# 32-row score tiles, v spread by DMAs, normalising on ScalarE, and one pair of head groups with keys on partitions

## The chip, the core and the metric

One core of a Trainium2 chip runs the whole program. Its engines work side by side, each through its own list of instructions in order, and wait for each other through semaphores: TensorE (PE, matrix products into PSUM; PEld are its weight loads), VectorE (DVE), ScalarE (ACT), GpSimd (POOL) and the DMA queues (SP issues nearly all of them here). PSUM has eight banks of 128 partitions by 512 float32. The metric is the device time of one execution in microseconds (us).

## The reference

Input x is (32 sequences, 32 tokens, 128 features), with one conditioning vector of 128 features for each sequence. Two transformer blocks follow each other, layer 0 and layer 1, both of this form, in float32:

```
shift, scale, gate (twice) = split(silu(c) @ W_ada + b_ada, 6)
h = layernorm(x) * (1 + scale) + shift
q, k, v = h @ Wq, h @ Wk, h @ Wv          # 16 heads of 8 channels; layer 1 adds biases
A = softmax(q k^T * const) over the 32 keys of the sequence
x = x + gate * ((A v) @ Wo + bo)
h = layernorm(x) * (1 + scale2) + shift2
x = x + gate2 * (gelu(h @ W1 + b1) @ W2 + b2)   # 512 hidden features in layer 0, 256 in layer 1
```

## The kernel before, in words

The 1,024 tokens are 8 tiles of 128 (4 sequences each), taken as 4 **chunks** of two tiles (256 tokens). Each chunk goes through about 30 **steps** per layer, and a table, `PLACES`, gives every step of every chunk a number; sorting by it gives one list, and each engine runs its own steps in that order. Nothing is decided at run time.

One chunk in one layer:

- `stat`, `aggr` (DVE): mean and variance of each token; `rstd` (POOL): add epsilon (L377), then power -0.5 (L382); `hat`: (x - mean) * rstd, on DVE (L528), but on POOL for the second normalisation of layer 0 (L397).
- `turn_hat` (PE transposes), `mod` (DVE, L540), `shift` (POOL, L404): features on partitions, scaled and shifted.
- `k`, `q`, `v` (PE, L684, L694). ScalarE then takes k four times, once per head within a group with the other heads masked to zero (`mask_k`, L427), q four times, once per group of four heads with the other groups zero (`copy_q`, L437), and v into a block-diagonal store in four pieces of 32 partitions (`copy_v`, L451).
- Heads are worked in two **pairs** of groups. `scores` (PE, L710): 16 products per pair, contraction over all 128 rows, each writing 32 query rows by 128 columns. Then `max` (DVE, L549), `sub` (DVE, L554, out of PSUM), `exp` (ACT, L458) and `turn` (DVE, L562), which transposes 32x32 blocks so that keys lie on partitions.
- `pv` (PE, L725): 32 products with v, a column of ones beside v giving the row sums; `inv`, `norm`, `fold` (DVE), `proj` (PE, L746), `gate` (DVE, L611), `turn_gate` (PE), `res` (DVE, L620). Layer 1 has `turn_rows` (PE, L734) and `rows` (DVE, L601) ahead of `proj`.
- The second half: normalise again, `ff1` (PE, L757), `gelu` (ACT, L466), `ff2` (PE, L765), `gate`, `turn_gate`, `res`. In layer 1 SP then stores the chunk.

PSUM banks before: two (`lin`) that k, q, v and ff1 take in turn, one for each chunk (`vecb`) for everything else, two (`scb`) for scores.

Of the kernel before, what the change touches and what calls it, by code (L numbers as in the profile page):

```python
# [12 lines left out]
P = 128  # L40
# [4 lines left out]
GROUPS = 4  # L45
# [29 lines left out]
B_Q, B_K = BIAS0 + 22, BIAS0 + 23  # L75
# [4 lines left out]
W_ADA, W_Q, W_K, W_V = 0, 6 * P, 7 * P, 8 * P  # L80
# [12 lines left out]
        "stat": ((5.0, 5.28, 6.52, 8.33), (27.82, 35.81, 40.31, 44.6)),  # L93
        "aggr": ((5.11, 5.59, 7.82, 8.53), (28.36, 35.96, 41.05, 44.71)),
        "cond": ((5.26,), (7.86,)),
        "rstd": ((6.11, 7.35, 8.1, 9.59), (28.46, 36.4, 41.77, 45.83)),
        "hat": ((7.1, 9.33, 8.58, 9.86), (29.47, 36.58, 41.92, 48.97)),
        "ada": ((7.45,), (9.75,)),
        "turn_hat": ((7.48, 10.28, 10.83, 11.26), (30.99, 39.07, 44.31, 49.8)),
        "mod": ((8.2, 11.2, 11.53, 11.54), (32.66, 40.15, 44.32, 50.33)),  # L100
        "shift": ((8.38, 12.19, 12.56, 13.81), (32.94, 40.28, 44.81, 51.26)),
        "k": ((8.4, 14.12, 18.07, 24.34),),
        "q": ((9.67, 13.02, 19.59, 21.64),),
        "mask_k": ((11.22, 15.61, 19.42, 26.97),),
# [22 lines left out]
    {
        "stat": ((43.01, 48.32, 55.73, 63.17), (73.7, 86.14, 84.66, 88.77)),
        "aggr": ((43.99, 48.34, 56.08, 64.42), (80.56, 86.16, 85.8, 89.55)),
        "cond": ((11.3,), (13.2,)),  # L130
        "rstd": ((44.4, 49.73, 56.85, 64.54), (81.41, 87.51, 86.38, 90.87)),
        "hat": ((44.76, 50.32, 57.33, 65.88), (82.01, 87.99, 87.31, 91.02)),
        "ada": ((11.97,), (14.04,)),
        "turn_hat": ((46.23, 50.47, 58.71, 66.14), (83.2, 88.11, 88.01, 91.96)),
        "mod": ((46.51, 51.98, 59.05, 66.7), (83.59, 90.32, 88.05, 92.03)),
        "shift": ((46.54, 52.47, 61.2, 68.06), (84.69, 92.34, 88.32, 94.1)),
        "k": ((47.6, 58.04, 62.0, 68.54),),
        "q": ((51.38, 55.86, 61.39, 68.82),),
        "mask_k": ((48.55, 59.71, 66.26, 69.58),),
        "copy_q": ((52.7, 57.34, 63.09, 70.48),),  # L140
        "scores": ((57.8, 62.21, 67.82, 73.12), (58.59, 64.49, 70.5, 74.58)),
        "max": ((58.93, 64.17, 68.37, 74.2), (59.67, 65.47, 70.75, 76.47)),
        "v": ((49.97, 74.68, 65.28, 71.69),),
        "sub": ((59.04, 65.08, 70.19, 77.08), (60.04, 66.04, 72.14, 77.38)),
        "copy_v": ((49.99, 74.72, 68.1, 74.29),),
        "exp": ((59.38, 67.17, 72.74, 77.36), (62.71, 68.65, 73.81, 77.64)),
        "turn": ((62.73, 69.95, 73.33, 78.2), (63.0, 70.6, 75.98, 78.51)),
        "pv": ((64.75, 76.22, 76.04, 78.52),),
        "inv": ((67.64, 79.12, 77.83, 80.78),),
        "norm": ((67.95, 79.83, 78.57, 81.09),),  # L150
        "fold": ((68.84, 80.57, 79.27, 83.22),),
        "proj": ((70.82, 82.52, 81.36, 86.63),),
        "gate": ((71.18, 83.62, 83.58, 86.69), (89.69, 96.03, 92.08, 97.27)),
        "turn_gate": ((72.59, 84.04, 83.85, 87.36), (90.75, 97.2, 93.55, 98.22)),
# [659 lines left out]
```

## Time and profile before

| | |
|---|---|
| device time, 3 runs | 105.72 us median (105.36 to 107.33) |
| profiled execution | span 104.2 us from first to last instruction; its own device time is not listed apart, and the median lies 1.5 us above its span |
| PE / DVE / ACT / POOL busy | 85.2 / 80.2 / 64.2 / 33.4 us |
| first scores of layer 0 / of layer 1 | 14.9 us / 58.7 us |
| last `turn` of layer 0 / of layer 1 ends | 36.9 us / 81.8 us |
| last `res` ends | 102.1 us |

The five times in the lower rows cut the span into five stretches: entry, attention of layer 0, mostly MLP of layer 0, attention of layer 1, and the end. Chunks overlap, so each stretch also holds steps of other kinds. Busy times of engines in one stretch may add to more than its length, since engines run side by side; an engine that is busy for nearly a whole stretch is the first suspect for its length.

### The profile page before, as it was taken

The page shows a single profiled execution, that of the slowest core. Times are in us where ns is not written, and L with a number is a line of the kernel's source. Part 1 is how long each engine was busy: PE and PEld are TensorE (multiplying, and loading weights), DVE is VectorE, ACT ScalarE, POOL GpSimd, SP SyncE. Part 2 cuts the span into 40 slices and gives each one's busy share as a digit, 9 for nine tenths or more (in the row PEclk, how much of TensorE's full clock was granted, in tenths as well). Part 3 has the DMA queues.
Part 4 walks back from the last instruction along what each step waited for, and adds up shares of the span by engine and source line. Part 5 has one row for each costly group of instructions (what it writes and reads, how often), then busy time and mean ns, then how long its engine had stood idle before and what let it go on. Part 6 is the DMA issues. An engine that isn't in the chain of part 4 may idle for free.

```text
span 104.2 us, 3370 instructions
## 1 busy us (share of the span) xinstructions
PE 85.2 (82%) x1330; PEld 65.0 (62%) x1330; DVE 80.2 (77%) x230; ACT 64.2 (62%) x142; POOL 33.4 (32%) x75
## 2 busy tenths in 40 slices
PE   6977899979688869999579998968795479669980
PEld 6967787657465555785357675955585346356650
DVE  5788927999999598598231497999999997978441
ACT  5100799998958973244888899998999500303510
POOL 7549540000053225778640202032000032545200
PEclk9999999999999999999999999999999966999999
DMA  2997000000000000000000000000000000000112
GB/s 63 363 293 301 28 9 0 0 6 0 6 0 3 6 0 6 0 0 3 0 0 0 6 0 0 6 0 0 9 6 0 6 0 0 0 0 0 57 50 101
DMA packets 2175, 3.47 MB, mean 33 GB/s; under 512 B 240, under 2 KB 1648, under 8 KB 2160
## 3 DMA queue, kind: packets, MB, share of 16 engines
q1 hardware_dynamic: 2016, 3.15, 8.8%
q8 instruction: 11, 0.18, 0.7%
q10 hardware_dynamic: 144, 0.11, 0.3%
q14 instruction: 4, 0.03, 0.1%
HBM read 2.73 MB, written 0.52 MB: 31 GB/s over the span
## 4 chain that ended last, share of the span: by engine, by line
PE 36%; DVE 33%; issue 12%; ACT 7%; POOL 7%; DMA 3%; POOLq 0%; DVEq 0%; ACTq 0%
PE vecb L765 9%; PE lin L757 8%; DVE row_max L549 7%; DVE probs_T L562 6%; PE vecb L668 6%; DVE probs L554 5%; POOL rstd L382 5%; ACT v_own L451 4%; PE scb L710 4%; DMA vec<-vectors_dram 3%; PE vecb L746 3%; DVE gated L611 3%; PE lin L684 2%; DVE x_tok L620 2%; DVE att L578 2%
## 5 line engine op out<-in xcount | busy, mean ns | idle before, releaser
L466 ACT ACTIVATE hidden<-lin,vec 128x256 f32<-128x256 f32 x24 | 10.9, 474 | 21.6 <-PE lin L757 21.6
L377 POOL TENSOR_SCALAR var_eps<-mean_var 128x2 f32<-128x2 f32 x16 | 3.6, 225 | 45.5 <-DVE mean_var L517 43.4
L710 PE MATMUL scb<-kT_mask,qT_group 128*32 128x128 f32 x512 | 16.8, 275 | 1.0 <-ACT kT_mask L427 0.6
L710 PEld LDWEIGHTS scb<-kT_mask,qT_group 128*32 128x32 f32 x512 | 13.4, 109 | 4.2 <-issue 2.2
L404 POOL TENSOR_TENSOR x_mod<-x_mod,ada 128x256 f32<-128x256 f32 x16 | 9.7, 614 | 15.3 <-DVE x_mod L540 15.3
L757 PE MATMUL lin<-x_mod,w 128*128 128x256 f32 x48 | 13.8, 400 | 0.7 <-ACT kT_mask L427 0.7
L451 ACT ACTIVATE v_own<-lin 32x256 f32<-32x256 f32 x32 | 12.6, 392 | 0.6 <-PE lin L694 0.3
L611 DVE SCALAR_TENSOR_TENSOR gated<-vecb,vec,ada 128x256 f32<-128x256 f32 x16 | 7.5, 472 | 5.9 <-PE vecb L765 5.5
L382 POOL TENSOR_TENSOR rstd<-var_eps,half_neg 128x2 f32<-128x2 f32 x16 | 11.6, 726 | 1.0
L549 DVE TENSOR_REDUCE row_max<-scb 128x16 f32<-128x512 f32 x16 | 10.7, 672 | 1.5 <-PE scb L710 1.5
L562 DVE STREAM_TRANSPOSE probs_T<-probs 128x512 f32<-128x512 f32 x16 | 11.0, 697 | 1.2 <-ACT probs L458 1.2
L765 PE MATMUL vecb<-hidden,w 128*128 128x256 f32 x48 | 11.6, 381 | 0.0
L458 ACT ACTIVATE probs<-probs 128x512 f32<-128x512 f32 x16 | 10.1, 645 | 2.3 <-DVE probs L554 2.0
L684 PE MATMUL lin<-x_mod,w 128*128 128x256 f32 x32 | 10.3, 412 | 1.1 <-ACT v_own L451 0.6
L528 DVE TENSOR_SCALAR x_hat<-x_tok,mean_var,rstd 128x128 f32<-128x128 f32 x24 | 7.7, 368 | 4.4 <-POOL rstd L382 4.3
L554 DVE TENSOR_TENSOR probs<-scb,row_max 128x512 f32<-128x512 f32 x16 | 10.6, 675 | 0.2
L427 ACT ACTIVATE kT_mask<-lin,vec 128x256 f32<-128x256 f32 x16 | 6.3, 497 | 7.0 <-PE lin L684 6.9
L725 PE MATMUL vecb<-v_own,probs_T 128*32 128x36 f32 x512 | 6.3, 201 | 4.3 <-issue 2.6
L757 PEld LDWEIGHTS lin<-x_mod,w 128*128 128x128 f32 x48 | 7.9, 189 | 3.1 <-ACT kT_mask L427 0.9
L668 PE MATMUL vecb<-vec,x_hat 128*128 128x128 f32 x32 | 6.5, 292 | 4.0 <-DVE x_hat L528 2.3
L765 PEld LDWEIGHTS vecb<-hidden,w 128*128 128x128 f32 x48 | 8.7, 190 | 1.2 <-issue 0.2
L725 PEld LDWEIGHTS vecb<-v_own,probs_T 128*32 128x32 f32 x512 | 5.6, 110 | 6.1 <-issue 6.1
(52 smaller groups left out, 137.6 us busy)
## 6 DMA issues: line engine op xcount, KB each, us to landing
w<-weights_dram SPq DMA_DIRECT2D x2, 384.0 KB, 5.2
w<-weights_dram SPq DMA_DIRECT2D x1, 576.0 KB, 6.1
x_tok<-x_dram SPq DMA_DIRECT2D x4, 128.0 KB, 3.5
out_dram<-x_tok SPq DMA_DIRECT2D x4, 128.0 KB, 1.7
w<-weights_dram SPq DMA_DIRECT2D x2, 192.0 KB, 5.2
w<-weights_dram SPq DMA_DIRECT2D x1, 320.0 KB, 7.0
vec<-vectors_dram ACTq DMA_DIRECT2D x1, 104.0 KB, 3.2
```

The source lines that it names most:

```text
L382: pool.tensor_tensor(rstd[:, c], var_eps[:, c], half_neg[:], ALU.pow).then_inc(rstd_ready, 1)
L451: last = act.activation(v_own[rows, c, :, :, b, 0:CH].rearrange("p t h c -> p (t h) c"), lin_bank(use)[rows, 0:CW].rearrange("p (n c) -> p ...
L466: act.activation(hidden[:, c, f], lin_bank(use)[:, 0:CW], GELU[layer], bias=column(B_FF1[layer] + f)).then_inc(lin_taken, 1)
L549: dve.tensor_reduce(row_max[:, c, pair], score_columns(layer, c, pair), AX_X, ALU.max).then_inc(max_ready, 1)
L554: dve.tensor_tensor(probs[:, c, pair].rearrange("p (n k) -> p n k", k=SEQ), score_columns(layer, c, pair), row_max[:, c, pair].unsqueeze(2 ...
L562: dve.transpose(probs_T[:, c, pair], probs[:, c, pair]).then_inc(probs_turned, 1)
L668: last = pe.transpose(dst[:, P * t:P * (t + 1)], src(t), ident)
L684: pe.matmul(dst[:, 0:CW], w[layer][:, at:at + P], x_mod[:, c], start=True, stop=True).then_inc(lin_ready, 1)
L710: last = pe.matmul(bank[QUAD * b:QUAD * (b + 1), cols], qT_group[:, c, PAIR * pair + i, seq], kT_mask[:, c, :, seq], start=True, stop=True)
L725: last = pe.matmul(dst[QUAD * g:QUAD * (g + 1), t, :, h, :], probs_T[:, c, g // PAIR, q], v_own[:, c, tile, HPG * g + h], start=True, stop ...
L757: pe.matmul(dst[:, 0:CW], w[layer][:, at:at + P], x_mod[:, c], start=True, stop=True).then_inc(lin_ready, 1)
L765: last = pe.matmul(dst[:, 0:CW], w[layer][:, at:at + P], hidden[:, c, f], start=f == 0, stop=f == FF[layer] - 1)
```

## The change

What it does:

- **Scores in 32-row tiles.** Instead of four zero-padded copies of q contracted over 128 rows, one plain copy is kept, and a product contracts only the 32 rows of its group. The two groups of a pair write to two different banks. Each pair so takes a slot of two banks (`slots`, two of them), and the other four banks (`work`) are shared by all other products, each taking the bank whose reader comes first in the table.
- **Pair 0 has keys on partitions.** For it q is the masked operand and k the plain one, so the scores come out transposed. Its maximum is taken by a reduction that transposes 32x32 blocks on the way and negates. POOL multiplies that with an identity pattern (`diag`, 128x512), PE adds it to the scores in PSUM with 8 products against ones (`shifted`), and ScalarE's exponential writes `probs_T` straight from PSUM (`exp_turned`). Pair 0 so has no `sub` and no `turn`; pair 1 keeps both.
- **v by DMAs.** ScalarE copies v once (128 partitions), and four DMAs from SP's queue put it into the block-diagonal store (`move_v`).
- **Normalising on ScalarE**: `hat` is scale and bias of an ACT copy in all four normalisations; DVE negates the mean (`neg`), POOL multiplies it with rstd (`center`); epsilon comes in through an extra group in `aggr`.
- All numbers of `PLACES` are new.

Core of the diff:

```
-        "hat": ((7.1, 9.33, 8.58, 9.86), (29.47, 36.58, 41.92, 48.97)),
+        "hat": {0: (7.08, 8.15, 12.4, 15.33), 1: (26.21, 33.83, 35.46, 40.96)},
...
+BANKS = 4
+def banks():
+    place, held = {}, [None] * BANKS
+    for writer in SCHEDULE:
+        if writer[0] in READER:
+            n = min(range(BANKS), key=lambda b: SCHEDULE.index(reader(*held[b])) if held[b] else -1)
+            place[writer] = (n, held[n])
+            held[n] = writer
+    return place
...
-LIN_BANKS, SCORE_BANKS = 2, 2
-VEC_BANKS = 4 // CHUNKS
+SLOTS = 2
...
+            def move_v(layer, c, _):
+                sp.wait_ge(act_taken, act_nth("copy_v", layer, c))
+                for b in range(SEQ_PER_TILE):
+                    rows = slice(QUAD * b, QUAD * (b + 1))
+                    sp.dma_start(v_own[rows, c, b], v_tok[rows, c]).then_inc(v_moved[c], 16)
...
+            def diagonal(layer, c, pair):
+                pool.wait_ge(max_ready, nth("max", layer, c, pair))
+                eye = vec[:, EYE0:EYE0 + QUAD]
+                pool.tensor_tensor(diag[:, c].rearrange("p (n q) -> p n q", q=SEQ),
+                                   eye.unsqueeze(1).broadcast_to([P, PAIR * CT * HPG, SEQ]),
+                                   row_max[:, c, pair].unsqueeze(2).broadcast_to([P, PAIR * CT * HPG, SEQ]),
+                                   ALU.mult).then_inc(diag_ready, 1)
...
+            def hat(layer, c, part):
+                act.wait_ge(mean_ready, nth("center", layer, c, part))
+                for t in range(CT):
+                    last = act.activation(x_hat[:, c, t], x_tok[:, CT * c + t], ACT.Identity,
+                                          scale=rstd[:, c, t:t + 1], bias=mean_rstd[:, c, t:t + 1])
...
-                for g in range(GROUPS):
-                    last = act.activation(qT_group[:, c, g], lin_bank(use)[:, 0:CW], ACT.Identity,
-                                          scale=column(GROUP0 + g), bias=bq_mask[:, g:g + 1] if layer else 0.0)
+                act.activation(plain_T[:, c], bank_of("plain", layer, c)[:, 0:CW], ACT.Identity,
+                               bias=column(B_PLAIN) if layer else 0.0).then_inc(act_taken, 1)
...
+            def exp_turned(layer, c, pair):
+                act.wait_ge(shifted_ready, nth("shifted", layer, c, pair))
+                act.activation(probs_T[:, c, pair].rearrange("p (i n) -> p i n", i=PAIR), slot_of(layer, c, pair),
+                               ACT.Exp, scale=SCORE_SCALE[layer]).then_inc(turned_ready, 1)
...
+                if pair == TURNED:
+                    dve.tensor_reduce(row_max[:, c, pair].rearrange("p (i n) -> p i n", i=PAIR),
+                                      score_columns(layer, c, pair), AX_X, ALU.max,
+                                      apply_transpose=True, negate=True).then_inc(max_ready, 1)
...
+                for t in range(CT):
+                    for b in range(SEQ_PER_TILE):
+                        for i in range(PAIR):
+                            group = slice(QUAD * (PAIR * pair + i), QUAD * (PAIR * pair + i + 1))
+                            seq = slice(P * t + SEQ * b, P * t + SEQ * (b + 1))
+                            last = pe.matmul(dst[QUAD * b:QUAD * (b + 1), i, P * t:P * (t + 1)],
+                                             plain_T[group, c, seq], masked_T[group, c, :, seq],
+                                             start=t == 0, stop=True, skip_group_check=True)
...
+            def shifted(layer, c, pair):
+                pe.wait_ge(diag_ready, nth("diag", layer, c, pair))
+                dst = slot_of(layer, c, pair)
+                for i in range(PAIR):
+                    for b in range(SEQ_PER_TILE):
+                        rows = slice(QUAD * b, QUAD * (b + 1))
+                        last = pe.matmul(dst[rows, i], one_quad[rows], diag[rows, c, CW * i:CW * (i + 1)],
+                                         start=False, stop=True, skip_group_check=True)
+                last.then_inc(shifted_ready, 1)
```

Where the new order matters, first place: PE at the start of layer 0's attention. Before (`scb` are score banks, `lin` the banks of k, q and v):

```order
L684 MATMUL lin1<-x_mod,w0 128x256
L710 MATMUL scb0<-kT_mask,qT_group 32x128 x16
L694 MATMUL lin0<-w0,x_mod 128x128 x2
L710 MATMUL scb1<-kT_mask,qT_group 32x128 x16
L710 MATMUL scb0<-kT_mask,qT_group 32x128 x16
L684 MATMUL lin1<-x_mod,w0 128x256
L710 MATMUL scb1<-kT_mask,qT_group 32x128 x16
```

With the change (L688 `scores`, L701 `shifted`, L716 `pv`, L659 projections, L669 v):

```order
L688 MATMUL slot0<-masked_T,plain_T 32x128 x16
L659 MATMUL work1<-x_mod,w0 128x256
L643 MATMUL work0<-vec,x_hat 128x128 x2
L688 MATMUL slot1<-masked_T,plain_T 32x128 x16
L669 MATMUL work3<-w0,x_mod 128x128 x2
L701 MATMUL slot0<-diag,one_quad 32x256 x8
L688 MATMUL slot0<-masked_T,plain_T 32x128 x16
L659 MATMUL work2<-x_mod,w0 128x256
L643 MATMUL work1<-vec,x_hat 128x128 x2
L659 MATMUL work0<-x_mod,w0 128x256
L688 MATMUL slot1<-masked_T,plain_T 32x128 x16
L716 MATMUL work3<-v_own,probs_T 32x4x9 x32
```

In layer 0 pair 0 always takes slot 0 and pair 1 slot 1; `shifted` and the next chunk's pair 0 stand right behind each other and use the same slot.

Second place: PE at the end of layer 1's attention. Before (L725 `pv`, L734 `turn_rows`, L746 `proj`):

```order
L725 MATMUL vecb2<-v_own,probs_T 32x4x9 x32
L725 MATMUL vecb1<-v_own,probs_T 32x4x9 x32
L725 MATMUL vecb3<-v_own,probs_T 32x4x9 x32
L734 MATMUL vecb2<-vec,att_T 128x128 x2
L734 MATMUL vecb1<-vec,att_T 128x128 x2
```

With the change (L725 is now `turn_rows`, L737 `proj`):

```order
L737 MATMUL work2<-att_rows,w1 128x256
L716 MATMUL work1<-v_own,probs_T 32x4x9 x32
L643 MATMUL work3<-vec,gated 128x128 x2
L701 MATMUL slot1<-diag,one_quad 32x256 x8
L716 MATMUL work0<-v_own,probs_T 32x4x9 x32
```

Before, the `pv` of three chunks stand together at the end; now two chunks have passed `proj` there, and two remain.

Third place: ScalarE around the first scores. Before:

```order
L427 ACTIVATE kT_mask<-lin0,vec 128x256 x4
L437 ACTIVATE qT_group<-lin1,vec 128x256 x4
L437 ACTIVATE qT_group<-lin0,vec 128x256 x4
L427 ACTIVATE kT_mask<-lin1,vec 128x256 x4
L451 ACTIVATE v_own<-lin0 32x32x8 x4
```

With the change:

```order
L438 ACTIVATE masked_T<-work0,vec 128x256 x4
L444 ACTIVATE plain_T<-work1 128x256
L430 ACTIVATE x_hat<-x_tok,mean_rstd,rstd 128x128 x2
L450 ACTIVATE v_tok<-work3 128x32x8
L444 ACTIVATE plain_T<-work2 128x256
```

One copy of the plain operand stands where four stood, one copy of v where four stood, and the normalising copies (L430) are new on this engine.

## Rows read from the trace of the kernel before

**Rows 1.** The page: busy us of each engine, share of span, instructions.

```profile
PE 85.2 (82%) x1330; PEld 65.0 (62%) x1330; DVE 80.2 (77%) x230; ACT 64.2 (62%) x142; POOL 33.4 (32%) x75
```

**Rows 2.** Stretches: length, busy us (instructions) of each engine, granted PE clock, DMA.

```profile
0.00:14.94 14.94, 12.29 (x74) 11.04 (x74) 10.89 (x42) 5.49 (x14) 9.79 (x23) 1.00 0.53 183
14.94:36.90 21.96, 18.55 (x487) 13.97 (x486) 19.33 (x40) 19.54 (x47) 2.80 (x7) 1.00 0.01 3
36.90:58.70 21.80, 19.40 (x152) 14.08 (x152) 13.35 (x48) 12.90 (x29) 11.51 (x27) 1.00 0.00 1
58.70:81.83 23.13, 18.92 (x491) 14.71 (x490) 21.09 (x49) 22.22 (x47) 3.08 (x6) 1.00 0.01 3
81.83:102.10 20.27, 16.05 (x130) 11.15 (x130) 15.57 (x54) 4.10 (x9) 6.23 (x12) 0.92 0.05 15
```

**Rows 3.** The chain that ended last: share of the span by engine.

```profile
PE 36%; DVE 33%; issue 12%; ACT 7%; POOL 7%; DMA 3%; POOLq 0%; DVEq 0%; ACTq 0%
```

**Rows 4.** Groups by shape: busy us, mean ns of one, idle before and releasers.

```profile
L710 PE MATMUL scb<-kT_mask,qT_group 128*32 128x128 f32 x512 | 16.8, 275 | 1.0 <-ACT kT_mask L427 0.6 <-ACT qT_group L437 0.4
...
L451 ACT ACTIVATE v_own<-lin 32x256 f32<-32x256 f32 x32 | 12.6, 392 | 0.6 <-PE lin L694 0.3
...
L765 PE MATMUL vecb<-hidden,w 128*128 128x256 f32 x48 | 11.6, 381 | 0.0
...
L562 DVE STREAM_TRANSPOSE probs_T<-probs 128x512 f32<-128x512 f32 x16 | 11.0, 697 | 1.2 <-ACT probs L458 1.2
...
L549 DVE TENSOR_REDUCE row_max<-scb 128x16 f32<-128x512 f32 x16 | 10.7, 672 | 1.5 <-PE scb L710 1.5
...
L554 DVE TENSOR_TENSOR probs<-scb,row_max 128x512 f32<-128x512 f32 x16 | 10.6, 675 | 0.2
...
L458 ACT ACTIVATE probs<-probs 128x512 f32<-128x512 f32 x16 | 10.1, 645 | 2.3 <-DVE probs L554 2.0
...
L404 POOL TENSOR_TENSOR x_mod<-x_mod,ada 128x256 f32<-128x256 f32 x16 | 9.7, 614 | 15.3 <-DVE x_mod L540 15.3
...
L528 DVE TENSOR_SCALAR x_hat<-x_tok,mean_var,rstd 128x128 f32<-128x128 f32 x24 | 7.7, 368 | 4.4 <-POOL rstd L382 4.3
```

**Rows 5.** Timeline around the first scores: start us, length us, engine, line.

```profile
11.17 1.57 ACT L427 ACTIVATE kT_mask<-lin,vec 128x256 f32<-128x256 f32 x4 [6.95 <-PE lin L684]
...
12.61 3.04 ACT L437 ACTIVATE qT_group<-lin,vec 128x256 f32<-128x256 f32 x8
...
14.94 0.81 PEld L710 LDWEIGHTS scb<-kT_mask,qT_group 128*32 128x32 f32 x32 [0.33 <-issue]
14.94 1.08 PE L710 MATMUL scb<-kT_mask,qT_group 128*32 128x128 f32 x32
```

**Rows 6.** Timeline: VectorE hands x_mod to GpSimd.

```profile
41.39 0.42 DVE L540 TENSOR_TENSOR x_mod<-vecb,ada 128x256 f32<-128x256 f32 x1
...
41.90 0.61 POOL L404 TENSOR_TENSOR x_mod<-x_mod,ada 128x256 f32<-128x256 f32 x1 [1.10 <-DVE x_mod L540]
```

**Rows 7.** One stretch in layer 0's MLP, columns as in Rows 2.

```profile
50.00:55.00 5.00, 3.28 (x17) 2.35 (x17) 1.36 (x4) 4.46 (x11) 2.61 (x6) 1.00 0.00 0
```

**Rows 8.** Timeline: VectorE's x_hat beside GpSimd's x_mod.

```profile
94.91 0.61 POOL L404 TENSOR_TENSOR x_mod<-x_mod,ada 128x256 f32<-128x256 f32 x1
...
94.98 0.89 DVE L528 TENSOR_SCALAR x_hat<-x_tok,mean_var,rstd 128x128 f32<-128x128 f32 x2 [0.32 <-POOL rstd L382]
```

**Rows 9.** Stretches around the clock's fall, columns as in Rows 2.

```profile
78.00:84.00 6.00, 2.94 (x197) 2.32 (x196) 5.83 (x16) 4.01 (x7) 0.45 (x2) 1.00 0.01 3
84.00:88.00 4.00, 3.67 (x12) 2.49 (x13) 3.39 (x13) 0.00 (x0) 0.93 (x2) 0.57 0.00 0
```

**Rows 10.** One DMA issue on SP's queue, and the last step of the timeline.

```profile
1.16 0.42 SPq L344 DMA_DIRECT2D w<-weights_dram  x1
...
101.67 0.42 DVE L620 TENSOR_TENSOR x_tok<-x_tok,vecb 128x256 f32<-128x256 f32 x1 [0.27 <-PE vecb L668]
```

**Rows 11.** DMA issues of the page: queue, KB each, us from issue to landing.

```profile
out_dram<-x_tok SPq DMA_DIRECT2D x4, 128.0 KB, 1.7
```

More of the change, by code:

```diff
@@ L127 @@
-    {
[L128 to L154, printed above, removed]
-        "res": ((72.91, 85.13, 84.24, 88.4), (91.26, 97.51, 94.26, 98.57)),
-        "ff1": ((84.73, 92.79, 89.81, 94.25), (85.77, 93.18, 90.23, 94.47)),
-        "gelu": ((85.26, 93.59, 91.11, 94.84), (88.26, 94.46, 91.16, 95.56)),
-        "ff2": ((88.27, 95.05, 91.57, 96.57),),
-        "turn_rows": ((69.45, 81.12, 80.17, 84.03),),
-        "rows": ((70.23, 81.63, 80.83, 84.3),),
@@ L168, in schedule @@
                                        for layer in range(2) for kind, parts in PLACES[layer].items()
-                                       for part, places in enumerate(parts)
+                                       for part, places in parts.items()
                                        for chunk, at in enumerate(places))]
-LIN_READER = {"k": "mask_k", "q": "copy_q", "v": "copy_v", "ff1": "gelu"}
 SCHEDULE = schedule()
+READER = {"masked": "mask", "plain": "copy", "v": "copy_v", "ff1": "gelu", "cond": "ada", "turn_hat": "mod", "pv": "norm",
+          "turn_rows": "rows", "proj": "gate", "ff2": "gate", "turn_gate": "res"}
@@ L177, in nth, with nth_of @@
+ACT_READERS = ("mask", "copy", "copy_v", "gelu")
+DVE_READERS = ("ada", "mod", "norm", "rows", "gate")
+VEC_WRITERS = ("cond", "turn_hat", "pv", "turn_rows", "proj", "ff2", "turn_gate")
+LIN_WRITERS = ("masked", "plain", "v", "ff1")
 def nth(kind, layer, chunk, part=0):
+    return nth_of((kind,), kind, layer, chunk, part)
+def nth_of(kinds, kind, layer, chunk, part=0):
     at = SCHEDULE.index((kind, layer, chunk, part))
-    return sum(s[0] == kind for s in SCHEDULE[:at + 1])
-GPSIMD_NORMS = ((0, 1),)
@@ L214, in before @@
+BANK = banks()
 def before(layer, part):
@@ L472, in _ @@
+                act.activation(hidden[:, c, f], bank_of("ff1", layer, c, f)[:, 0:CW], GELU[layer],
+                               bias=column(B_FF1[layer] + f)).then_inc(act_taken, 1)
+            run({"hat": hat, "mask": mask, "copy": copy, "copy_v": copy_v, "exp": exp,
+                 "exp_turned": exp_turned, "gelu": gelu})
         @block.vector
@@ L712, in scores @@
[L712 to L719 removed]
+                pe.wait_ge(act_taken, max(act_nth("mask", layer, c), act_nth("copy", layer, c)))
```

551 lines of the change are left out of this document (270 added, 281 removed).

## The prediction

> **What bounds the kernel now.** I read the busy times first: PE 85.2 us and DVE 80.2 us of a span of 104.2 us, so no engine bounds the whole [rows 1]. The chain of waits says the same, PE 36%, DVE 33% [rows 3]. So I cut the span into five stretches [rows 2] and asked each for its own limit:
>
> - Entry, to the first scores at 14.94 us.
> - Attention of layer 0, 21.96 us: DVE 19.33, ACT 19.54, PE 18.55. Three engines at about 85%, with DVE's three passes per pair (maximum, subtraction, transposition) as the longest steps.
> - Mostly MLP of layer 0, 21.80 us: PE 19.40, so PE, with 2.40 us of gaps.
> - Attention of layer 1, 23.13 us: ACT 22.22 and DVE 21.09 are both full, PE has 18.92.
> - The end, 20.27 us: nothing is full but a chunk's own sequence of steps, and the PE clock is 0.92 on the mean.
>
> I work against the profiled execution, span 104.2 us, and add the 1.5 us by which the median of the runs shown, 105.72 us, lies above it.
>
> **The new operations, bounded.**
>
> *A pair's scores.* 16 pairs took 16.8 us, 1.05 us each, 0.066 us per product of 128 columns (L710) [rows 4]. An unpacked product of 256 columns took 11.6/24 = 0.48 us (L765) [rows 4], so 128 columns alone would be 0.24 us: four column tiles run almost fully side by side. With two row groups as well, eight could: 16 x 0.24/8 = 0.48 us. Bounds 0.48 and 1.05; I take 0.50, since the column tiles already overlap 3.6 times.
>
> The Trainium skill (TensorE: Matmul & The Clock Gate, Part 3) reports sixteen 32x32 tiles running 10.6 times as fast as one after another, which would put a pair nearer 0.5 than 1.05; no row here shows row tiles.
>
> *Adding the maximum (`shifted`).* 8 products of 256 columns. Four at a time with the overlap of L710: 8 x 0.48/3.6 = 1.07 us; none overlapping: 3.84 us. I take 1.0, because the four already differ in their column tile, which is the overlap the trace shows.
>
> *Transposing maximum.* The plain one takes 0.67 us, a transposition of the same size 0.70 (L549, L562) [rows 4]. Bounds 0.67 and 1.37; I take 0.67, since the transposition alone runs at the rate of the plain pass.
>
> *Diagonal on GpSimd.* 0.61 us for 256 columns of two operands (L404) [rows 4]; twice the columns is 0.61 to 1.23. I take 1.15.
>
> *Exponential out of PSUM*: as L458, 0.65 us. *Handoff between engines*: x_mod ended at 41.81 on DVE and started at 41.90 on GpSimd [rows 6]; I take 0.12 each.
>
> **The change, stretch by stretch.**
>
> *Entry: -1.7.* Before, ScalarE makes four masked copies from 11.17 (1.57 us) and four copies of q (8 in 3.04 us, 0.38 each), and PE starts the scores at 14.94 [rows 5]. Now four masked copies and one plain one: 11.17 + 1.57 + 0.38 = 13.1, with a handoff 13.2. The normalising chain ahead of it loses one small GpSimd step and gains another, and moves `hat` from DVE to ACT, two instructions for two: I take it as even, -0.2 to +0.4.
>
> *Attention of layer 0: -2.6.* DVE loses four subtractions and four transpositions, 4 x 1.37 = 5.5 us. ACT loses 3 of 4 plain copies and 3 of 4 copies of v per chunk (0.38 and 0.39 each), about 8 us, and gains a few `hat`. Neither bounds it any more. What comes instead is a loop: pair 0 of every chunk holds slot 0 from its scores to its exponential: 0.50 + 0.67 + 1.15 + 1.0 + 0.65 + five handoffs 0.60 = 4.57 us, four times 18.3. In PE's list `shifted` waits for the diagonal, and the next pair 0 right behind it for the exponential; two projections, a `turn_hat` and a `pv` are queued behind, and DVE and ACT wait for these. I put 1.1 us on that: 19.4 us. PE's own load agrees: 18.55 - 8 x 0.55 + 4 x 1.0 = 18.2 us.
>
> *MLP of layer 0: -2.4.* PE's products are the same; what goes is gaps. In five of these microseconds PE was busy 3.28 us, while ACT was busy 4.46 [rows 7] with masked copies and the four copies of v: PE waited for one of two banks that k, q, v and ff1 share. One copy of v for four (1.2 us less a chunk), and any of four banks, should take most of the 2.40 us. Bounds: 0 (the gaps come back at another wait) and -2.4; I take all of it, since the same work in a shorter list of copies leaves ACT half empty.
>
> *Attention of layer 1: -2.5.* DVE 21.09 - 5.5 = 15.6; ACT 22.22 - 8 = about 14 and four new `hat` pairs behind it. PE is left: 18.92 - 8 x 0.55 + 4 x 1.0 = 18.5, and at a busy share of 0.90, near that of the MLP stretch, 20.6 us.
>
> *The end: -3.5.* Between 84 and 88 us the granted clock was 0.57 on the mean, that is mostly 1.2 of 2.4 GHz, after six microseconds in which PE was busy 2.94 us; its 3.67 us there would take half at full clock: -1.8 [rows 9]. Then, `pv` of three chunks stood together at the end, and now two remain (second place in the order). DVE's 15.57 us there are three chunks' attention ends and four MLPs; I estimate one attention end as a ninth to a tenth: -1.7.
>
> *v by DMAs: 0.* Four issues of 0.42 us [rows 10] and 1.7 us to landing as for the stores [rows 11] make 3.4 us from ACT's copy to `pv`, where four ACT copies took 1.6. SP has nothing else queued in mid-kernel. At least one pair's loop of 4.6 us lies between v and `pv` in PE's list for every chunk, which covers it. Without cover it costs 1.8 a chunk.
>
> *GpSimd beside DVE: 0.* While GpSimd ran x_mod, DVE's two x_hat took 0.89 us where two take at most 0.74 (L528) [rows 4, 8]. Eight diagonals could so cost DVE eight times 0.2 to 1.15 us. DVE has 4 us of room per attention stretch, and the maxima read PSUM, so I put nothing.
>
> The Trainium skill (SBUF — State Buffer, "SBUF: two separate sides") says that DVE and GpSimd share one pair of ports as an exclusive lock for a whole instruction. It speaks against the diagonals; the trace agrees with a delay, of 0.15 us in that pair of rows.
>
> Sum: -1.7 - 2.6 - 2.4 - 2.5 - 3.5 = -12.7, so 104.2 - 12.7 = 91.5 of span, **93.0 us** of device time.
>
> **The rivals.**
>
> *Dearer loop (0.15).* Row tiles do not overlap (scores stay 1.05) and the transposing maximum costs both passes (1.37). The loop becomes 4.57 + 0.55 + 0.70 = 5.8: +5.0 in layer 0, and PE's 8 x 0.55 = +4.4 in layer 1: 102.4. One alone gives 97 to 98. For: no row shows either. Against: the overlap of column tiles.
>
> *The clock falls oftener (0.10).* It fell after a stretch in which PE was half busy [rows 9]. Shorter scores and waits for the diagonal thin PE out in both attention stretches. Two falls at 1.8, and the one at the end kept: 93.0 + 5.4 = 98.4. Against: my PE load there is 90%.
>
> *The adding products run one after another (0.04): slower.* `shifted` at 3.84 us instead of 1.0 adds 2.84 to each of eight loops, and to PE: 93.0 + 22.7 = 115.7. It decides from 2.9 us each, (107.8 - 93.0)/8 above 1.0. For: a product that adds to what PSUM holds, into banks that DVE has just read, occurs nowhere in this trace. Against: they lie in four column tiles, as L710.
>
> *The pieces of v come late (0.04): no change.* 1.8 us in each of eight `pv`, with the chunk's rest and PE's list behind: 93.0 + 14.4 = 107.4 at most, 104 to 107 if most of it shows. Against: the distance in the order.
>
> *Better (0.07).* PE's gaps close in the attention stretches too: two times 1.5 us, and the end loses one more: 89 or less.
>
> **The numbers.** The forecast has 0.60, between 90 and 96. The range 89 to 99 leaves out the better case below, and above the upper half of the dearer loop (0.05), the late v and the slow adding: 0.20. About 2% is what a measurement of this kernel can tell from no change, 103.6 to 107.8. Faster: 0.60 + 0.10 + 0.07 + 0.14 of the dearer loop = 0.91. Within 2%: the late v and 0.01 = 0.05. Slower: 0.04.
>
> **What would show it.** First scores at about 13.2 us. In layer 0 the start of pair 0's scores every 4.6 us, with PE waiting for POOL and then for ACT. A pair's scores at 0.5 us, `shifted` at 1.0, the diagonal at 1.15, the transposing maximum at 0.7. ACT below 15 us and DVE below 16 in layer 1's attention. The first scores of layer 1 at about 52 us, the last `res` about 89.4, and the clock at 1.0 near the end. I am wrong if PE's waits for POOL or for the pieces of v are long, if the loop is over 5.5 us, or if the end keeps its 20 us.

## The result, and the profile after

The changed kernel takes **102.39 us** (median of 4 runs, 101.36 to 103.02) beside 106.12 us of the kernel before on the same chip, a ratio of 0.970 with a 95% interval of 0.965 to 0.975: 3% faster. The forecast was 93.0 us, range 89 to 99. The sign is right, the size is not: 3.7 us came where 12.7 were forecast. Here and below a ratio leaves out runs more than 1.5% above the fastest of their kernel, a median does not. Below, the profiled execution, 102.1 us with a span of 100.3, is set against the stretches of [rows 2].

Busy times and the chain of waits by engine, to be read beside [rows 1, 3]:

```profile
PE 84.6 (84%) x1458; PEld 62.0 (62%) x1458; DVE 66.3 (66%) x207; ACT 57.7 (57%) x126; POOL 34.6 (35%) x65
...
PE 61%; ACT 22%; issue 7%; DVE 5%; POOL 2%; POOLq 1%
```

VectorE lost 14 us of work and left the chain (33% to 5%). TensorE lost nothing, has 128 product records more (the trace has two for each product, and as many weight loads), and its share of the chain rose from 36% to 61%.

The five stretches, cut at the same events as before (columns as in [rows 2]):

```profile
0.00:14.42 14.42, 11.92 (x72) 10.85 (x72) 7.83 (x37) 6.34 (x15) 7.17 (x19) 1.00 0.58 190
14.42:38.18 23.76, 19.36 (x549) 12.55 (x549) 16.74 (x36) 13.21 (x31) 6.84 (x9) 0.97 0.11 28
38.18:57.27 19.09, 18.74 (x149) 14.46 (x148) 11.27 (x45) 13.85 (x31) 6.78 (x14) 0.95 0.01 2
57.27:82.04 24.77, 21.88 (x567) 14.72 (x566) 19.55 (x51) 16.10 (x35) 8.70 (x13) 1.00 0.11 27
82.04:98.20 16.16, 12.72 (x124) 9.41 (x124) 10.95 (x40) 8.16 (x18) 5.12 (x10) 1.00 0.06 18
```

| stretch | forecast | measured |
|---|---|---|
| entry | -1.7 | -0.5 |
| attention, layer 0 | -2.6 | **+1.8** |
| MLP, layer 0 | -2.4 | -2.7 |
| attention, layer 1 | -2.5 | **+1.6** |
| end | -3.5 | -4.1 |

The MLP and the end did what was said (TensorE's gaps in the MLP stretch went from 2.40 to 0.35 us, and the granted clock of the end is 1.00, not 0.92). Both attention stretches became longer instead of shorter. Groups by shape, to be read beside [rows 4]:

```profile
L688 PE MATMUL slot<-masked_T,plain_T 32*32 32x128 f32 x512 | 10.6, 273 | 3.2 <-ACT probs_T L456 3.2
...
L402 POOL TENSOR_TENSOR diag<-vec,row_max 128x512 f32<-128x512 f32 x8 | 8.4, 1048 | 20.7 <-DVE row_max L534 20.7
...
L534 DVE TRANSPOSE_TENSOR_REDUCE row_max<-slot 128x16 f32<-128x512 f32 x8 | 5.7, 714 | 4.1 <-PE slot L688 4.1
...
L456 ACT ACTIVATE probs_T<-slot 128x512 f32<-128x512 f32 x8 | 4.8, 598 | 2.2 <-PE slot L701 2.1
```

So the new operations cost nearly what was put on them. The time is between them. This is the second turn of pair 0's loop in layer 0 (timeline: start, length, engine, line):

```profile
20.91 1.05 POOL L402 TENSOR_TENSOR diag<-vec,row_max 128x512 f32<-128x512 f32 x1 [3.30 <-DVE row_max L534]
...
21.23 0.67 PE L688 MATMUL slot<-masked_T,plain_T 32*32 32x128 f32 x32
...
21.83 0.77 PE L716 MATMUL work<-v_own,probs_T 128*32 128x36 f32 x64
...
22.53 0.71 PE L669 MATMUL work<-w,x_mod 128*128 128x128 f32 x4
...
23.17 1.07 PE L701 MATMUL slot<-diag,one_quad 32*32 32x256 f32 x16
...
24.30 0.60 ACT L456 ACTIVATE probs_T<-slot 128x512 f32<-128x512 f32 x1
```

The diagonal is ready at 21.96; `shifted` (L701) starts at 23.17, since scores of pair 1, a `pv` and a v stand ahead of it in TensorE's list. And this is the fourth turn:

```profile
31.98 0.69 PE L716 MATMUL work<-v_own,probs_T 128*32 128x36 f32 x55
34.92 0.29 PE L716 MATMUL work<-v_own,probs_T 128*32 128x36 f32 x9 [2.25 <-issue]
35.13 0.70 PE L737 MATMUL work<-att_T,w 128*128 128x256 f32 x2
35.67 0.38 PE L643 MATMUL work<-vec,x_hat 128*128 128x128 f32 x2
35.98 1.42 PE L701 MATMUL slot<-diag,one_quad 32*32 32x256 f32 x16
```

TensorE stops for 2.25 us between the 55th and the 56th of 64 records of one `pv`, where no semaphore stands ("issue": nothing that the profile shows). The diagonal had been ready since 33.51. Windows behind it (columns as in [rows 2]):

```profile
35.00:36.50 1.50, 1.50 (x25) 1.00 (x29) 1.24 (x4) 0.30 (x1) 0.00 (x0) 1.00 0.00 0
36.50:40.00 3.50, 3.50 (x19) 2.23 (x12) 1.81 (x6) 2.84 (x5) 0.61 (x1) 0.51 0.02 5
```

1.6 us after TensorE went on, its granted clock fell to 1.2 GHz for 3.4 us.

### The profile page after: what moved, and what is told of

Read it like the earlier page. It is cut to its first block, busy times and chain, and to the rows that moved or that the text cites. A ratio compares the mean times of both kernels' runs of the same rounds, so it can differ in the third digit from the quotient of the medians.

```text
span 100.3 us, 3565 instructions
## 1 busy us (share of the span) xinstructions
PE 84.6 (84%) x1458; PEld 62.0 (62%) x1458; DVE 66.3 (66%) x207; ACT 57.7 (57%) x126; POOL 34.6 (35%) x65
## 4 chain that ended last, share of the span: by engine, by line
PE 61%; ACT 22%; issue 7%; DVE 5%; POOL 2%; POOLq 1%
PE work L748 10%; PE slot L688 8%; PE work L756 7%; ACT masked_T L438 7%; PE work L659 6%; PE slot L701 6%; PE slot L625 5%; PE work L643 5%; PE work L716 5%; ACT x_hat L430 5%; ACT probs_T L456 3%; PE work L737 3%; ACT hidden L465 3%; PE work L669 3%; PE work L635 2%
## 5 line engine op out<-in xcount | busy, mean ns | idle before, releaser
L430 ACT ACTIVATE x_hat<-x_tok,mean_rstd,rstd 128x128 f32<-128x128 f32 x32 | 13.9, 489 | 9.2 <-POOL mean_rstd L396 9.2
L390 POOL TENSOR_TENSOR rstd<-mean_var,half_neg 128x2 f32<-128x2 f32 x16 | 11.1, 696 | 20.7 <-DVE mean_var L516 20.6
L402 POOL TENSOR_TENSOR diag<-vec,row_max 128x512 f32<-128x512 f32 x8 | 8.4, 1048 | 20.7 <-DVE row_max L534 20.7
L465 ACT ACTIVATE hidden<-work,vec 128x256 f32<-128x256 f32 x24 | 10.8, 473 | 7.0 <-PE work L748 6.9
L748 PE MATMUL work<-x_mod,w 128*128 128x256 f32 x48 | 13.9, 416 | 0.4 <-POOL x_mod L410 0.4
L688 PE MATMUL slot<-masked_T,plain_T 32*32 32x128 f32 x512 | 10.6, 273 | 3.2 <-ACT probs_T L456 3.2
L756 PE MATMUL work<-hidden,w 128*128 128x256 f32 x48 | 11.5, 382 | 0.0
L688 PEld LDWEIGHTS slot<-masked_T,plain_T 32*32 32x32 f32 x512 | 6.8, 104 | 7.3 <-issue 6.1
L748 PEld LDWEIGHTS work<-x_mod,w 128*128 128x128 f32 x48 | 8.5, 201 | 3.8 <-DVE gated L590 1.3
L659 PE MATMUL work<-x_mod,w 128*128 128x256 f32 x32 | 9.7, 401 | 0.0
L756 PEld LDWEIGHTS work<-hidden,w 128*128 128x128 f32 x48 | 8.8, 190 | 1.2 <-ACT hidden L465 0.2
L716 PE MATMUL work<-v_own,probs_T 128*32 128x36 f32 x512 | 6.5, 199 | 3.7 <-issue 2.2
L716 PEld LDWEIGHTS work<-v_own,probs_T 128*32 128x32 f32 x512 | 5.5, 109 | 5.9 <-issue 4.3
L701 PE MATMUL slot<-diag,one_quad 32*32 32x256 f32 x128 | 9.0, 393 | 0.0
L534 DVE TRANSPOSE_TENSOR_REDUCE row_max<-slot 128x16 f32<-128x512 f32 x8 | 5.7, 714 | 4.1 <-PE slot L688 4.1
```

The source lines that it names most:

```text
L390: pool.tensor_tensor(rstd[:, c], mean_var[:, c, :, 1], half_neg[:], ALU.pow).then_inc(rstd_ready, 1)
L430: last = act.activation(x_hat[:, c, t], x_tok[:, CT * c + t], ACT.Identity, scale=rstd[:, c, t:t + 1], bias=mean_rstd[:, c, t:t + 1])
L465: act.activation(hidden[:, c, f], bank_of("ff1", layer, c, f)[:, 0:CW], GELU[layer], bias=column(B_FF1[layer] + f)).then_inc(act_taken, 1)
L659: pe.matmul(dst[:, 0:CW], w[layer][:, at:at + P], x_mod[:, c], start=True, stop=True).then_inc(lin_ready, 1)
L688: last = pe.matmul(dst[QUAD * b:QUAD * (b + 1), i, P * t:P * (t + 1)], plain_T[group, c, seq], masked_T[group, c, :, seq], start=t == 0, s ...
L701: last = pe.matmul(dst[rows, i], one_quad[rows], diag[rows, c, CW * i:CW * (i + 1)], start=False, stop=True, skip_group_check=True)
```

## The experiments

Three theories were tried: **A, order**: the loop's steps stand behind others in the in-order lists. **B, price**: the loop's operations and waits cost this in any order. **C, pause**: TensorE's stop, for which two causes were thought of: the DMAs of v, or TensorE having no instructions to run. Unless said otherwise a kernel differs from the changed one by its diff alone, of which the main lines are shown; "changed kernel" stands for 102.39 us, ratio 0.970. Ratios are to the kernel before, run beside it; what is read from a trace is read from one profiled execution.

**E1, another order.** All numbers of the table were made again from the durations in the trace of the changed kernel.

```
-        "cond": {0: (5.2,), 1: (5.9,)},
+        "cond": {0: (2.50,), 1: (1.00,)},
-        "shifted": {0: (15.23, 19.3, 23.82, 28.5)},
+        "shifted": {0: (14.75, 21.00, 27.50, 33.00)},
...
```

> The changed kernel with another order of its steps on each engine (the table of places alone); every operation, buffer and wait rule is as it was. Theory A (order): each attention stretch is long because the steps of the loop of pair 0 stand in the in-order lists behind steps that are not ready (the product that adds the maximum behind scores of pair 1, v and the product with v; the exponential behind masks and x_hat on ScalarE). With an order made from the durations that the trace of the changed kernel shows, the last exponential of pair 0 in layer 0 starts at 31 to 33 us instead of 37.45, the first scores of layer 1 at 51 to 53 instead of 57.3, the last residual at 91 to 93 instead of 97.8, and the time is 95 to 97.5 us. Theory B (price): the four operations of the loop take what they take in any order, so the time stays within 1.5 us of 102.4. Theory C (pause): TensorE's pause of 2.25 us in layer 0 and the 3.4 us at 1.2 GHz behind it are the loss; they stay, and the time is above 100.

107.9 us, ratio 1.019 (1.009 to 1.028). A's and B's times were missed. C's held, with the stop there and the time above 100, but it was not the stop that made this time. That was a slip in the order: a conditioning product that layer 1 does not need so early waits until 11.04 us for weights, and the first scores start at 23.66 instead of 14.42. From there to the end of the span it takes 83.0 us, the changed kernel 85.9. TensorE's stop is there again, 1.94 us, inside another `pv`, after 59 records.

**E2, no shift.**

```
             def exp_turned(layer, c, pair):
-                act.wait_ge(shifted_ready, nth("shifted", layer, c, pair))
+                act.wait_ge(scores_ready, nth("scores", layer, c, pair))
...
-            run({... "diag": diagonal, "shift": shift})
-            run({... "scores": scores, "shifted": shifted, "pv": pv, ...})
```

> Left out: the turning maximum, the diagonal on GpSimd and the product that adds the maximum, of all eight first pairs (their exponential is taken of the scores as they are). The order of all the rest is that of the changed kernel. Theory A (order): what stands ahead of the exponential and of the next scores in the lists of TensorE and ScalarE stands there still, so only 1 to 3 us come back, 99.5 to 101.5 us, although 8 x (0.71 + 1.05 + 1.06) = 22.6 us of work is gone. Theory B (price): at least the 8 us by which the two attention stretches missed come back: 95 us or less. Theory C (pause): the pause stays or moves, and the time falls by under 1 us unless the pause is gone.

108.2 us (105.3 to 111.0). All four runs are slower than any of the changed kernel, which no theory expected. The clock went: windows of this kernel, columns as in [rows 2]:

```profile
0.00:18.70 18.70, 14.19 (x144) 12.26 (x144) 10.07 (x41) 10.15 (x25) 7.78 (x20) 0.99 0.46 155
18.70:46.10 27.40, 23.99 (x424) 16.73 (x424) 13.66 (x36) 11.57 (x26) 2.45 (x5) 0.51 0.07 19
```

Late in a wait of TensorE for ScalarE, of 2.17 us, the clock fell, and nearly all of layer 0's attention ran at 1.2 GHz. So this run cannot price the loop; it shows that a kernel with less work for TensorE can take longer.

**E3, v by copies.**

```
-                act.activation(v_tok[:, c, :, :, 0:CH] ..., ACT.Identity).then_inc(act_taken, 1)
+                for b in range(SEQ_PER_TILE):
+                    rows = slice(QUAD * b, QUAD * (b + 1))
+                    last = act.activation(v_own[rows, c, b, :, :, 0:CH] ..., bank_of("v", layer, c)[rows, 0:CW] ...)
-                    sp.dma_start(v_own[rows, c, b], v_tok[rows, c]).then_inc(v_moved[c], 16)
```

> v goes to its four own places by four ScalarE copies of 32 rows for each chunk, as in the kernel before, instead of one copy and four DMAs. Theory A (order, ScalarE's list): some 1.1 us more on ScalarE for each of 8 chunks, in lists that already hold up the loop: slower by 1 to 5 us, 103.5 to 107.5. Theory C in the form that the DMAs of v cause TensorE's pause (by their landing or by taking the queues from something else): the pause of 2.25 us in the product with v of chunk 2 is gone, and the time is 99 to 102. The prediction's own step (the DMAs of v cost nothing) expects no change from the waits of the product with v, since no such wait was seen.

106.54 us, ratio 1.010 (1.003 to 1.017). Undoing this part costs 4 us, as A said. The stop is still there (2.0 us, after the same record), so the DMAs of v do not cause it.

**E4, 64 more TensorE instructions at the start.**

```
-BUSY = (11, 2, 4)
+BUSY = (7, 2, 4)
+TINY = 20      # products of 128x128 by 2 columns behind the idle ones
```

> At the start, where TensorE only keeps itself busy, four of the eleven idle products are replaced by twenty very small ones: 64 more instructions of TensorE ahead of everything, in about the same time. If the pause of 2.25 us is a shortage of instructions (TensorE has used up those that were brought), it moves to another place of the program, or is gone or shorter: no longer after the 55th product of the product with v of chunk 2. If it comes from the operands of that product (v by DMA, probabilities), it stays exactly there. Time 99 to 104 us.

116.1 us in a single run, above the 99 to 104 expected. The tiny products took 8.5 us, and the start is lost (first scores at 25.49). But the stop moved, within the same `pv`:

```profile
46.00 0.40 PE L719 MATMUL work<-v_own,probs_T 128*32 128x36 f32 x23
48.51 0.57 PE L719 MATMUL work<-v_own,probs_T 128*32 128x36 f32 x41 [2.11 <-issue]
```

From the 55th record to the 23rd: 32 records, each with its weight load, are 64 instructions. Counting TensorE's records (products and weight loads) from the start, the stop comes at number 1217 in the changed kernel, E1, E3 and E4. It belongs to a number, not to a place in the program. The kernel before has a short stop at the same number, 0.32 us:

```profile
37.03 0.45 PE L725 MATMUL vecb<-v_own,probs_T 128*32 128x36 f32 x28 [0.75 <-issue]
37.80 0.54 PE L725 MATMUL vecb<-v_own,probs_T 128*32 128x36 f32 x36 [0.32 <-issue]
```

**E5, the order again**, without E1's slip.

```
-        "shifted": {0: (15.23, 19.3, 23.82, 28.5)},
+        "shifted": {0: (14.25, 21.25, 26.75, 34.00)},
...
```

> Again only the table of places differs from the changed kernel; the first such order had put a product of the conditioning of layer 1 first, which held the start by 9 us, and this one keeps the changed kernel's first step. Theory A (order): from the measured durations along the new lists, first scores at 12.8 us (changed kernel 14.42), last exponential of pair 0 in layer 0 starts at 33 (37.45), first scores of layer 1 at 51 to 53 (57.27), last residual at 91.5 to 93.5 (97.78), time 95.5 to 97.5 us. Theory B (price): the loop costs the same in any order, 101 to 103.5 us. Theory C (TensorE runs out of instructions): the pause at TensorE's instruction number 1217 is there again, wherever that falls in the program, and the two stretches with the many small products gain at most half of what A says: 98 to 100.5 us.

99.5 us, ratio 0.935 (0.928 to 0.942): 3.4 points of ratio better. C's expectation held, those of A and B were missed. The stop, still at number 1217, is 1.0 us, and no fall of the clock follows:

```profile
30.33 0.66 PE L710 MATMUL work<-v_own,probs_T 128*32 128x36 f32 x50
31.99 0.34 PE L710 MATMUL work<-v_own,probs_T 128*32 128x36 f32 x14 [1.01 <-issue]
```

So this run does not part order from stop: a shorter stop is in its gain.

**E6, the maximum added by two wide products.**

```
-                for i in range(PAIR):
-                    for b in range(SEQ_PER_TILE):
-                        rows = slice(QUAD * b, QUAD * (b + 1))
-                        last = pe.matmul(dst[rows, i], one_quad[rows], diag[rows, c, CW * i:CW * (i + 1)], ...
+                for i in range(PAIR):
+                    last = pe.matmul(dst[:, i], one_block[:], diag[:, c, CW * i:CW * (i + 1)], ...
```

> The product that adds the maximum is done as two products of 128 rows against a block matrix of ones instead of eight of 32 rows: 24 fewer TensorE instructions and about 0.2 us less of TensorE for each first pair, in the changed kernel's order. Theory A (order): the step is not where the loop waits most, 0.3 to 1.5 us gained, 101 to 102. Theory B (price): up to 8 x 0.2 = 1.6 us gained. Theory C (TensorE runs out of instructions): its instruction number 1217 falls some 72 instructions later in the program, behind the product with v of chunk 2; the pause is at that number again or is gone, and with 192 instructions fewer the time falls by 2 to 4 us, 98.5 to 100.5.

98.42 us, ratio 0.928 (0.921 to 0.934): 4 us for an edit whose products measure 1.03 to 1.13 us by their records, against 1.06 and more. No stop in layer 0; a short one of 0.43 us in layer 1 comes at TensorE's number 2241, four times 256 behind 1217. C's expectation (98.5 to 100.5) was met but for 0.1 us; A and B had put the time higher.

**E7, x_hat on VectorE.**

```
-                    last = act.activation(x_hat[:, c, t], x_tok[:, CT * c + t], ACT.Identity, ...
+                    last = dve.tensor_scalar(x_hat[:, c, t], x_tok[:, CT * c + t], rstd[:, c, t:t + 1],
+                                             mean_rstd[:, c, t:t + 1], ALU.mult, ALU.add)
```

> Undoes one part of the change: x_hat is normalised by VectorE (two operations for each chunk) instead of ScalarE, in the changed kernel's order. ScalarE loses 16 x 0.88 = 14 us of work, VectorE (66 us busy) gets about 10. Theory A (order): VectorE's list is the fuller one in the stretches that miss, and x_hat there stands ahead of the maxima: slower by 1 to 5 us, 103.5 to 107.5. Rival (ScalarE's list holds up the exponential of the loop, so x_hat on ScalarE is what made the stretches long): 2 to 4 us faster, 98.5 to 100.5.

106.8 us (104.2 to 106.9). All four are slower than any of the changed kernel, as A said: the part earns its place.

**E8, wide products and an order made for them.** Diffs of E5 and E6 together.

> The order made from the measured durations, and the product that adds the maximum in two wide products, together; the order is made for these. Theory A: first scores at 12.9, last exponential of pair 0 in layer 0 starts at 31.3, first scores of layer 1 at 51 to 52.5, last residual at 91 to 93, time 95 to 97 us. Theory B: 100 or more. Theory C: better than the new order alone by 1 to 3 us, since 192 instructions fewer have to be brought to TensorE.

98.62 us, ratio 0.924 (0.917 to 0.931), 1.2 points better than E5, though the intervals overlap. That is what C expected; A's 95 to 97 us were missed. The two gains overlap. In layer 1 TensorE now waited 1.1 us for pieces of v, whose chain was:

```profile
62.48 0.59 SPq L362
63.07 0.04 issue
63.11 3.66 DMA v_own<-v_tok
66.77 0.14 issue
66.91 0.78 PE work L714 x50
```

Eight such issues stood in a row on SP's queue, 0.6 us each where [rows 10] had 0.42.

**E9, the same with v counted right** in the order.

> The wide product that adds the maximum, and an order made again from measured durations, now with what the last order missed: four DMAs of v take 2.5 us to issue and land up to 3.7 us behind the last issue, as its trace showed (TensorE waited 1.1 us for them in layer 1). Theory A and C together: last exponential of pair 0 in layer 0 starts at 31, first scores of layer 1 at 50 to 51.5, last residual at 90.5 to 92.5, time 94.5 to 97 us, about 1 us below the order before it. If the orders are as good as each other on the chip, 97 to 98.5.

**95.7 us** (95.51 to 98.09, 6 runs), ratio 0.913 (0.908 to 0.918). The fastest version, as expected. It lies inside the forecast's range, but it is not the kernel that was forecast. Its stretches:

```profile
0.00:12.40 12.40, 9.85 (x64) 9.35 (x64) 7.54 (x34) 5.67 (x14) 6.97 (x21) 1.00 0.64 221
12.40:33.70 21.30, 19.94 (x515) 15.32 (x515) 17.16 (x40) 15.09 (x35) 7.65 (x11) 1.00 0.13 32
33.70:49.49 15.79, 15.62 (x139) 12.30 (x138) 10.18 (x41) 11.61 (x28) 6.80 (x14) 1.00 0.01 2
49.49:75.16 25.67, 22.91 (x523) 16.28 (x522) 20.14 (x53) 17.18 (x36) 7.79 (x11) 1.00 0.10 26
75.16:91.61 16.45, 12.81 (x124) 9.27 (x124) 11.18 (x41) 8.16 (x18) 6.03 (x12) 1.00 0.05 17
```

No stop, the clock at 1.00 throughout, and TensorE busy for 94% and 99% of the two stretches of layer 0 (attention and MLP). From E6 to E9 only the order changes, and neither has a stop in layer 0: the four turns of pair 0's loop there take 19.0 us (12.80 to 31.76) instead of 20.7 (13.90 to 34.56). That is A without C, 1.7 us.

**E10, the old loop**, with an order made for it.

```
-TURNED = 0
+TURNED = None      # no diag, shifted, exp_turned; sub, exp, turn for both pairs
```

> The loop of the first pair is undone: both pairs of each chunk have queries on partitions, and go through maximum, subtraction, exponential and turning, as the second pair does; v by DMAs, x_hat on ScalarE and the 32-row tiles stay, and the order is made from the measured durations for this. The prediction's step says that the loop takes the subtraction and the turning of 8 first pairs off VectorE, 8 x 1.39 = 11.1 us; VectorE then has 77 us of work. If that is what the change lives on: 101 to 107 us, though it has 256 TensorE instructions fewer. Rival (the loop costs as much as it takes away, through its instructions and its waits): 96 to 99.5.

105.8 us, ratio 0.995 (0.990 to 1.000), within the 101 to 107 expected. VectorE has 75.7 us of work, 22.30 of 26.06 us in layer 0's attention. The clock fell too (0.87 in that stretch). So the new loop, with its wide products, is worth about 8 points of ratio once both have an order of their own (E9); how much of that is the clock, no run parts.

**E11, fewer idle products.**

```
-BUSY = (11, 2, 4)
+BUSY = ((3, 512), (1, 256), (1, 512))      # products, columns
```

> Only TensorE's idle products at the start are changed: 5 long ones (512 or 256 columns) instead of 17 of 128 columns, in about the same time, with 48 TensorE instructions fewer ahead of everything. Theory C (TensorE runs out of instructions): its instruction number 1217 falls 48 instructions later in the program, in the product that adds the maximum of chunk 3; the pause moves there and is 1 to 2 us, or shorter, the stretch at 1.2 GHz behind it may go, and the time is 98.5 to 101.5. Theories A and B: nothing that they speak of has changed, 101.9 to 102.9 us, with the pause where it was.

101.1 us, ratio 0.963 (0.956 to 0.970), against 0.970 (0.965 to 0.975): 1.3 us better by the medians, but the intervals overlap. The traces tell it apart. In the profiled execution the stop is where C put it, in `shifted` of chunk 3 (number 1217), and nearly gone, with no fall of the clock behind it:

```profile
33.76 0.83 PE L702 MATMUL slot<-diag,one_quad 32*32 32x256 f32 x9
34.84 0.63 PE L702 MATMUL slot<-diag,one_quad 32*32 32x256 f32 x7 [0.25 <-issue]
```

The loop's last turn takes 5.1 us (31.02 to 36.13) instead of 7.1 (30.91 to 38.05). The MLP stretch behind it, now at full clock, is about 1 us shorter, but layer 1's attention is 1.2 us longer (25.98), with a wait of 1.3 us for a masked copy that the changed kernel did not have. So only part of the gain reaches the end.

**E12, E6 with 72 TensorE instructions more at the start.**

```
-BUSY = (11, 2, 4)
+BUSY = (5, 2, 4)
+TINY = 24      # products of 32x32 by 32 columns behind the idle ones
```

> The kernel with the wide product that adds the maximum (97.8 us), and at the start of TensorE's list 24 very small idle products in place of 6 of the 11 idle ones: 72 TensorE instructions more ahead of everything, so that its instruction number 1217 falls into the product with v of chunk 2 again, as in the changed kernel. Theory C (TensorE runs out of instructions): the pause comes back there, 1 to 2.2 us, perhaps with the stretch at 1.2 GHz behind it, and the time goes up by 1 to 4 us, 99 to 102. Rival (the wide product gained by its own shorter time and its fewer changes between tile sizes): no pause, and 97.3 to 98.5 us, but for what the start itself loses, seen in the start of the first scores (13.90).

103.9 us, ratio 0.977 (0.966 to 0.988), above the 99 to 102 expected. The time itself proves little: the profiled execution took 109.7 us, and its start lost 5.2 us (first scores at 19.09 instead of 13.90). But the stop is back, at number 1217:

```profile
40.41 0.70 PE L724 MATMUL work<-v_own,probs_T 128*32 128x36 f32 x56
43.06 0.27 PE L724 MATMUL work<-v_own,probs_T 128*32 128x36 f32 x8 [1.95 <-issue]
```

The loop's last turn takes 7.7 us (39.34 to 47.06) where E6 took 4.4 (30.13 to 34.56). With E6 this shows C by putting the stop back while the product that adds the maximum stays the wide one. What the stop costs is read from that one turn, not from the ratio.

## Why the prediction was wrong

**What held.** The forecast's loop of 4.57 us was 0.67 + 0.71 + 1.05 + 1.06 + 0.60 and 0.44 of handoffs, 4.53 us. Scores were dearer than 0.50, the diagonal and the handoffs cheaper. MLP and end came as forecast, the MLP in part by luck, since its first 1.8 us ran at 1.2 GHz, which no term had. GpSimd beside VectorE cost the maxima nothing that counts (the plain one 680 ns, before 672). Waits for v were nil.

**What failed first: the 1.1 us for TensorE's queue in layer 0.** The prediction named what is queued, then put one small number on it. Measured, `shifted` starts after the diagonal's end by 0.06, 1.21, 1.32 and 2.47 us: 5.1 us. Of the turns' length about 2 us (E11) to 3 us (E6 against E12) hang on the stop and the fall of the clock, and another 1.7 us on the order (E6 to E9). In E9 the same four starts come 0.31, 1.41, 0.06 and 0.06 us after the diagonal, and the four turns take 19.0 us, near the forecast: the queue was avoidable, and not the price of the loop. The changed kernel's four turns take 4.93, 5.70, 5.86 and 7.14 us, 23.6 for a forecast of 19.4.

**What failed second: TensorE's load in layer 1.** The forecast had 18.5 us at a busy share of 0.90; the share was 0.88, but the load 21.88. TensorE's groups in this stretch:

```profile
L688 PE MATMUL slot<-masked_T,plain_T 32*32 32x128 f32 x256 | 5.4, 274 | 1.0 <-ACT probs_T L456 1.0
L701 PE MATMUL slot<-diag,one_quad 32*32 32x256 f32 x64 | 4.3, 380 | 0.0
...
L748 PE MATMUL work<-x_mod,w 128*128 128x256 f32 x3 | 1.1, 414 | 0.0
```

Scores 5.4 where 4.0 were put, adding 4.3 where 4.0 were put; the other half of the difference are steps of other chunks that the new order puts into this stretch (L748, `ff1`, is the largest). This is not healed by any order tried: E9 has 22.91 us of TensorE in 25.67 there. What stays open is how far that stretch can be shortened at all.

**The entry** missed by 1.2 us for the same reason. ScalarE had masked copies and plain copy done at 13.35, as forecast (13.2). TensorE was then inside products that the first scores do not need:

```profile
13.12 0.85 PE L635 MATMUL work<-s_cond,w 128*128 128x32 f32 x6
...
13.81 0.68 PE L659 MATMUL work<-x_mod,w 128*128 128x256 f32 x2
...
14.42 0.67 PE L688 MATMUL slot<-masked_T,plain_T 32*32 32x128 f32 x32
```

E9 starts its first scores at 12.40: its copies are done at 12.16, 1.2 us earlier, and TensorE takes them up 0.24 us later.

**Sum.** Up to the end of the last `res` the forecast had 89.4 us and the changed kernel 98.2: entry 1.2, layer 0's attention 4.4, layer 1's attention 4.1, less 0.3 and 0.6. E9 ends it at 91.6 with the same mathematics and nearly the same prices, so most of the miss was order and instruction supply: theory B falls as the main cause. In layer 1's attention it does not fall: there the dearer scores and adding products are part of the miss, and no order gained.

**The rivals.** None was it. "Dearer loop" gave the right time (102.4) by prices that were not measured. "The clock falls oftener" had the right symptom: it fell once, but after the stop, and not at the end. That 256 TensorE instructions more would have to be brought was in neither the sum nor a rival.

## What to carry to other kernels

When a change adds a step that waits, read the other engines' lists for what stands between its release and its turn, and price each item, entry by entry; a lump sum for "the queue" is where this forecast broke. Count instructions as well as microseconds on an engine that runs hundreds of products of 24 to 42 ns (32 of `pv` in 0.77 us, 16 of `scores` in 0.67): wide products that look no cheaper than many small ones can save more than the difference in their times (E6). And a part of a change can be right while the order that came with it hides it: here another order, and two wide products in place of eight small ones, were worth another 6.7 us.

## What the runs showed of the hardware

- **TensorE can run out of instructions.** TensorE stops at number 1217 in eight kernels: the changed one, E1, E3, E4, E5, E7 (2.25 us), E11 and E12. In the changed kernel the trace's instruction queue (`q8 instruction: 12, 0.20, 0.9%` on its page) carries 12 packets of 16 KB for 3,062 TensorE records, one for 255 (254 to 274 in the other kernels). The packet before the stop of the changed kernel ran from 32.10 to 33.59 us and began with 81 records left; TensorE went on 1.33 us after it landed. In the other seven it went on 1.31 to 1.49 us after the landing. The Trainium skill (Advanced Engine Details and Errata, "Sequencer and Instruction Queues") says that an engine's instruction store has lines of 16 KB, 256 instructions each. The trace agrees with the size, and E6's stop, 1,024 records behind 1217, with the number. Why the packet began so late, no run here shows.
- **An idle TensorE costs twice.** With stops of 1.94 to 2.25 us the clock fell to 1.2 GHz for 3.4 us (changed kernel, E1, E3, E4, E7, E12), with a wait of 2.17 us for 27 us (E2); after 1.0 us (E5) and 0.25 us (E11) it did not fall. A stop of such length is not needed: E6's last stretch, whose longest wait is 0.86 us, has a granted clock of 0.90.
- **A start at half pace.** In the profiled executions of E4 and E12, whose first microseconds had tiny products in place of idle ones of 128 columns, TensorE's products took about twice as long until near 32 and 30 us: in E12 two projections took 2.01 us at 12.89, where the changed kernel took 1.10 at 10.80. The windows read a granted clock of 1.00 there, but the trace's first clock event comes only at 29.85 us in E12 and 32.77 in E4 (5.83 in the changed kernel), so which level these products ran at, no row shows.
- **The reduction that transposes costs nearly what the plain one does**: 714 ns against 680 for 128x512 (L534 and L538, eight each).
